# The first norm's scaling moved from VectorE to GpSimd, with 1/std written to SBUF

**Trace summary.** How to read it: one execution, slowest core, us unless ns; L and a number is a source line. 1 busy time by engine, 2 the same in 40 slices (tenths; PEclk the granted TensorE clock), 3 DMA queues, 4 the chain that set the end, 5 groups by cost and what they waited for, 6 DMA issues and landing times.

```text
span 3269.8 us, 155211 instructions
## 1 busy us (share of the span) xinstructions
PE 2899.8 (89%) x67324; PEld 1905.3 (58%) x67324; DVE 2453.0 (75%) x8607; ACT 1884.5 (58%) x2133; POOL 1464.7 (45%) x2621
## 2 busy tenths in 40 slices
PE   5789998989999998899999899899899989864998
PEld 3656666666665665666666566566666656622333
DVE  3878788778788787878878878787787887826444
ACT  5455665666675665566566566556666656543222
POOL 2545544643753654464374365446437436500000
PEclk8899999999999999999999999999999999976999
DMA  3001001101100100110110110011011011020000
GB/s 111 4 24 45 30 18 45 45 3 45 45 20 28 45 30 18 45 35 14 45 45 10 38 45 24 25 45 36 12 45 45 10 38 36 24 82 0 7 10 10
DMA packets 54544, 105.00 MB, mean 32 GB/s; under 512 B 6768, under 2 KB 34800, under 8 KB 53920
## 3 DMA queue, kind: packets, MB, share of 16 engines
q1 hardware_dynamic: 50464, 82.98, 7.4%
q10 hardware_dynamic: 3456, 12.58, 1.4%
HBM read 66.18 MB, written 29.36 MB: 29 GB/s over the span
## 4 chain that ended last, share of the span: by engine, by line
PE 55%; DVE 26%; ACT 10%; issue 8%; POOL 1%; DMA 1%; SPq 0%; DVEq 0%; POOLq 0%; ACTq 0%
PE acc L662 19%; PE ring L621 12%; DVE red L1042 10%; PE ring L573 5%; DVE red L1110 4%; ACT score L864 4%; PE red L567 3%; DVE score L1082 2%; PE ring L584 2%; PE acc L749 2%; PE ring L738 2%; PE ring L739 2%; PE acc L601 1%; ACT L767 1%; PE ring L513 1%
## 5 line engine op out<-in xcount | busy, mean ns | idle before, releaser
L1289 POOL TENSOR_TENSOR q_t<-q_t,score 128x32 f32<-128x32 f32 (+5 forms) x2304 | 998.8, 434 | 180.5
L621 PE MATMUL ring<-big 32*32 32x64 f32 (+5 forms) x26688 | 870.2, 283 | 105.8 <-ACT score L864 65.9
L662 PEld LDWEIGHTS acc<-score,big 32*32 32x32 f32 x37440 | 774.8, 135 | 303.1 <-issue 247.5
L662 PE MATMUL acc<-score,big 32*32 32x128 f32 (+6 forms) x37440 | 904.3, 248 | 43.0 <-issue 40.9
L1042 DVE TENSOR_TENSOR red<-red,score 128x32 f32<-128x32 f32 (+5 forms) x2520 | 759.5, 301 | 156.0 <-ACT score L864 84.6
L621 PEld LDWEIGHTS ring<-big 32*32 32x32 f32 x26688 | 631.0, 135 | 364.8 <-issue 313.0
L864 ACT ACTIVATE score<-ring 128x1024 f32<-128x1024 f32 (+3 forms) x456 | 420.0, 938 | 494.6 <-PE ring L621 494.3
L1082 DVE TENSOR_TENSOR score<-ring,score 128x64 f32<-128x64 f32 (+6 forms) x3312 | 662.5, 274 | 0.8
L884 ACT ACTIVATE score<-score 128x1024 f32<-128x1024 f32 (+3 forms) x456 | 430.3, 969 | 274.5 <-DVE score L1082 264.4
L1274 POOL TENSOR_TENSOR n_t<-big,n_t 128x1024 f32<-128x1024 f32 x24 | 56.9, 2371 | 943.1 <-ACT n_t L879 943.1
L1264 POOL TENSOR_TENSOR big<-big 128x512 f32<-128x512 f32 x240 | 301.8, 1258 | 267.5 <-DMA v_scratch<-big 250.6
(11 more groups left out here) (194 smaller groups left out, 2853.3 us busy)
## 6 DMA issues: line engine op xcount, KB each, us to landing
wb_s<-in_wb SPq DMA_DIRECT2D x24, 581.0 KB, 4.8
h_in<-h_scratch SPq DMA_DIRECT2D x24, 512.0 KB, 3.6
v_scratch<-big SPq DMA_DIRECT2D x24, 512.0 KB, 2.7
big<-v_scratch SPq DMA_DIRECT2D x384, 32.0 KB
res<-h_scratch SPq DMA_DIRECT2D x24, 512.0 KB, 3.6
h_scratch<-att ACTq DMA_DIRECT2D x24, 512.0 KB, 3.3
wa_s<-in_wa SPq DMA_DIRECT2D x24, 193.5 KB, 2.4
score<-in_x_t SPq DMA_DIRECT2D x8, 512.0 KB, 6.2
```

The lines of the kernel that those rows point to most:

```text
L621: last = mm(view_block(dst[p, c:c + n], rs), kd[p, :, j], view_queries(qry[p, :], rs), start=True, stop=True)
L662: last = mm(view_queries(acc[p, :], rs), vd[p, :, j], view_block(score[p, col + off:col + off + n], rs), start=(j == 0), stop=(j == LAST_H ...
L1289: P.tensor_tensor(r, r, s, ALU.add).then_inc(s_den, 1)
```

**Old kernel.**

| what | value |
|---|---|
| median of 3 runs | 3269.25 us (3266.34 to 3269.29) |
| profiled execution, its own time | 3271.56 us |
| its span in the profile | 3269.8 us |
| mean granted TensorE clock | 0.962 |
| TensorE busy | 2899.8 us (89%) |
| VectorE busy | 2453.0 us (75%) |
| ScalarE busy | 1884.5 us (58%) |
| GpSimd busy | 1464.7 us (45%) |
| VectorE, scaling in the first norm (line 942, from acc) | 48 of 686 ns |

**Reference program.**

```python
def layer(h, p):
    scores = jnp.einsum('bhqd,bhkd->bhqk', q, k) * scale * smask   # smask: (i & j) == 0
    a = jax.nn.softmax(scores, axis=-1)
    att = jnp.einsum('bhqk,bhkd->bhqd', a, v)... @ wo + bo_
    h = _ln(h + att, g1, be1)            # first norm
    ff = jax.nn.gelu(h @ w1 + b1_) @ w2 + b2_
    h = _ln(h + ff, g2, be2)             # second norm

def _ln(h, g, b, eps=1e-05):
    m = h.mean(-1, keepdims=True); v = h.var(-1, keepdims=True)
    return (h - m) * jax.lax.rsqrt(v + eps) * g + b
```

**Change tried.** ScalarE's 1/std of the first norm goes to `h_sq` in SBUF instead of staying in `acc` in PSUM. GpSimd multiplies it by the centred values in place, in two halves, after its subset sums of the following iteration. VectorE's slot after unit 8 becomes empty. GpSimd's iteration 0, which has no preceding tail, is written ahead of the loop, and the last norm behind it. The second norm is as before.

```diff
-        DVE_SLOT = {4: ["add_att"], 6: ["centre0"], 8: ["norm0"]}
+        DVE_SLOT = {4: ["add_att"], 6: ["centre0"], 8: []}
...
-            def ln_rstd(n, banks=acc):
+            def ln_rstd(n, banks, spread=False):
                 for t in range(2):
                     act.wait_ge(s_lln, n + t + 1)
-                    A(banks[:, t * HALF:(t + 1) * HALF], banks[:, t * HALF:(t + 1) * HALF], ACT.Exp, scale=-0.5)\
+                    A(h_sq[:, t * HALF:(t + 1) * HALF] if spread else banks[:, t * HALF:(t + 1) * HALF], banks[:, t * HALF:(t + 1) * HALF], ACT.Exp, scale=-0.5)\
                         .then_inc(s_lstd, 1)
...
-                    ln_rstd(n + arg, NORM_BANKS[arg])
+                    ln_rstd(n + arg, NORM_BANKS[arg], spread=not arg)
...
-            with pool.Fori(0, ITERS) as it:
+            def first_norm(i):
+
+                n = i * ITER_LN + PRE_LN
+                for t in range(2):
+                    cols = slice(t * HALF, (t + 1) * HALF)
+                    pool.wait_ge(s_lstd, n + t + 1)
+                    P.tensor_tensor(h_sq[:, cols], h_sq[:, cols], res[:, cols], ALU.mult).then_inc(s_lnorm, 1)
+
+            def iteration(it, with_tail=True):
...
+                if with_tail:
+                    first_norm(it - 1)
                 pool.wait_ge(s_e0, it + 1)
                 pool.wait_ge(s_z, zb + 11)
                 P.tensor_tensor(n_t[:], ct, n_t[:], ALU.mult).then_inc(s_ec, 1)
...
+            iteration(0, with_tail=False)
+            with pool.Fori(1, ITERS) as it:
+                iteration(it)
+            first_norm(ITERS - 1)
```

**Predicted.** The prediction took TensorE, fed by ScalarE, to bound the kernel where the change acts. It counted 20 of 23 iterations at 0.55 us, 11 us, plus 1 us in the last tail: 3281 us, range 3270 to 3290.

**Outcome.** Run time stayed within half a per cent, up by 0.39%.

| | before | changed kernel |
|---|---|---|
| median of 10 runs | 3269.27 us (3265.87 to 3279.32) | 3282.51 us (3277.19 to 3290.46) |
| ratio | | 1.0039, 95% interval 1.0027 to 1.0051 |
| span of the profiled execution | 3269.8 us | 3284.4 us |
| VectorE busy | 2453.0 us | 2421.8 us |
| GpSimd busy | 1464.7 us | 1527.7 us |

The kernel became 13.2 us slower. VectorE lost 31 us of work and nothing came of it.

The account below looks back on a forecast made before the run.

Parts of the forecast that it names:

- VectorE's relief is worth nothing: Score phase: taking 1.29 us of multiplications per iteration off VectorE gains nothing, as it follows ScalarE's copies and nothing waits for it.
- The durations: First norm: one half takes GpSimd about 1.2 us; the copy of unit 10 moves 0.6 to 0.7 us later.
- The total: Whole kernel: 11 us from the score phases plus 1 us in the last tail, giving 3281 us.
- 20 of 23 iterations at 0.55 us: Score phase: the late copy of unit 10 delays TensorE in these iterations, 11 us; lower TensorE clocks hide it otherwise.
- a slack of 0.1 us: TensorE between units 11 and 12: a 0.07 us gap, taken to absorb 0.1 of the 0.6 to 0.7 us delay.
- The last tail: Last norm, where nothing overlaps it: GpSimd's scaling adds 1 us.
- The rival: Score phase: GpSimd early enough or slower clocks hide it, VectorE's relief saves 0.3 us each; 3262 us; faster by over 0.2%: 0.08.

**Why the prediction was right.**

**The main cause.** The kernel got 13.2 us slower (3269.27 to 3282.51 us, ratio 1.0039, interval 1.0027 to 1.0051) because ScalarE's second affine step waits for GpSimd's second product, and the copy of score unit 10 stands behind it in ScalarE's order, while TensorE needs that copy to begin unit 12. In the trace, 1/std to the copy of unit 10 went from 3.29 to 3.92 us, and TensorE's wait for the copy from 0.45 to 1.06 us at full clock. Two experiments show it from both ends. With VectorE scaling again and the rest of the change kept, the kernel took 0.9991 of before (0.9975 to 1.0007). With GpSimd scaling, but ScalarE's affine steps moved behind the copy of unit 10, it took 0.9998 (0.9984 to 1.0011), with GpSimd's two products as long as before the move. The same move in the kernel before gave 0.9990 (0.9977 to 1.0003). So GpSimd's scaling cost 0.0039 of the time with the affine steps ahead of the copy, and 0.0008, within scatter, with them behind it; a small part of the return may be the move's own gain.

**The step "VectorE's relief is worth nothing" held.** VectorE's busy time fell by 31 us (2453.0 to 2421.8) and its idle time ahead of the running maxima rose by 41 (156.0 to 196.6). It follows ScalarE's copies and only waits for them sooner. The clean comparison is between the two kernels with the affine steps behind the copy of unit 10. There, with GpSimd scaling, VectorE was busy 30.9 us less (2453.8 to 2422.9) and idle ahead of the running maxima 33.9 us more (143.6 to 177.5), and the stretches from 1/std to exp(-max) sum to 605.86 us against 607.02.

**The durations held.** One half was put at about 1.2 us on GpSimd, from half of a product of 1,024 columns; it took 1.27. The copy of unit 10 was to move by 0.6 to 0.7 us; it moved by 0.63. By the Trainium skill, "GPSIMD Engine Reference", section "Engine selection", ordinary elementwise work belongs on VectorE, since GpSimd takes roughly twice as long with two inputs. The trace agrees: 1,267 ns against 688 for the same 128x512 product from SBUF when VectorE did it again, a factor of 1.84. The page alone does not give the cost, which was not the extra 1.2 us for both halves but the 0.6 us of it that fell ahead of a copy.

**The total was right partly by luck.** The prediction counted 20 of 23 iterations at 0.55 us, from a slack of 0.1 us in one iteration. That iteration had a granted clock of 0.80 during unit 11 and was no typical one. At full clock there was no slack but a wait of 0.45 us already; at a clock of 0.63 or less there was more than 0.6 us of slack. After the change the wait stood in 14 of 23 iterations, at 0.39 to 1.07 us. So the number of iterations was too high, and the cost of one, at full clock 0.61 us, a little too low.

TensorE's recorded waits grew by 10.4 us, but not all of that is the change. It added 0.61 us in each of the 9 iterations at full clock and 3.2 us in the 5 between, 8.7 us together. The rest is the wait of 0.45 us that full clock brings in either kernel, met in 9 iterations of this execution instead of 5. The stretch from 1/std to exp(-max) grew by 11.03 us where 11 was forecast, and it grew by about 0.5 us in the iterations without the wait too (26.91 to 27.43 us), where the prediction, which let a slow unit 11 hide the delay, had nothing. What lengthens those is not shown. Two single traces with different clocks do not settle the sum to a microsecond.

**The last tail held.** There no scores run beside it, and GpSimd's longer product shows in full. From the 1/std to ScalarE's next work behind the affine steps it was 5.06 us before and 6.22 after, 1.16 us more, where 1 us was forecast; from the 1/std to the end, 388.06 and 389.09 us.

**Left out of the prediction.** The part ahead of the first norm took 2.78 us more in the trace. 1.1 us of it repeats: GpSimd's sums of iteration 0, for which VectorE waits, took 50.07 to 50.24 us in the changed kernel and the three variants of it, which have iteration 0 ahead of the loop, and 49.04 to 49.06 in the two kernels without. The prediction gave the iteration written apart no cost. The remaining 1.7 us stays open: the start of the first norm's 1/std also moved between 200.16 and 203.27 us among the three variants.

**The rival did not come.** The strongest way to a faster kernel was that slower clocks hide the late product while VectorE's relief shortens the end of the score phase. The first half happened in 9 of 23 iterations as far as TensorE's wait goes, but those iterations were not shorter than before. The second half, put at 0.3 us in each iteration, did not come: with the affine steps behind the copy of unit 10, where GpSimd's product is off TensorE's path, relieving VectorE shortened the stretch from 1/std to exp(-max) by 1.2 us over 23 iterations (607.02 to 605.86), 0.05 us in each.

**What stays open.** With only one half on GpSimd the kernel took 1.0019 of before (1.0005 to 1.0032), about 6 us, while the wait that this study is about accounts for 1.1 us of it (0.56 instead of 0.45 us in ten iterations) and the iteration written apart for another 1.1. The stretch that holds the wait was not longer than before, 616.67 us against 618.62. With the affine steps moved in the kernel before, that stretch was 11.6 us shorter, far more than the waits that went with it (2.3 us), while the measured time fell by 3.3 us; both are open.

**What to carry to other kernels.**

Moving work from a busy engine to an idle one is worth what the busy engine's followers wait for it, and costs what the new engine's result is late by at the first in-order queue behind it. Here the busy engine was a follower itself, and the late result held up an unrelated copy on ScalarE's queue; with that copy put ahead of the waiting step, GpSimd's scaling cost 0.0008 of the time instead of 0.0039. Read slack in several iterations and at each granted clock: one iteration showed 0.1 us here, while it was -0.45 us at full clock and over 0.6 us at 0.63 or less. And a wait that grew in the list may have grown because more iterations met full clock, so count it at each clock before calling it the change's.

**What the runs showed of the hardware that was not expected.**

Writing the first iteration of GpSimd's loop apart made its 96 additions 1.1 us longer (50.07 to 50.24 us against 49.04 and 49.06), with the same instructions on the same data. In the 23 iterations in the loop they took 49.00 to 49.27 us in every kernel.

The granted clock in the few microseconds of one unit, read in 23 like iterations of one execution, ranged from 0.50 to 1.00, and went with the wait that a delay of 0.63 us on ScalarE brought TensorE: 0.61 us more at full clock, 0.39 to 0.82 us where there was none at 0.68 to 0.76, and none at 0.63 or less.
